# One 120-row matmul of the inverse transform becomes an 80-row and a 40-row matmul

### Which function is being tuned?

```python
x_ft = jnp.fft.rfft2(x, norm='ortho')
out = jnp.einsum('bixy,ioxy->boxy', x_ft[:, :, :M1, :M2], w.astype(x_ft.dtype))   # M1 = M2 = 20
out_ft = jnp.zeros((B, w.shape[1], H, W // 2 + 1), dtype=x_ft.dtype)
out_ft = out_ft.at[:, :, :M1, :M2].set(out)
x1 = jnp.fft.irfft2(out_ft, s=(H, W), norm='ortho')
x2 = jnp.einsum('bchw,oc->bohw', x, cw) + cb[None, :, None, None]
x = gelu(x1 + x2)
```

### What does the change do?

The second copy of the high rows is no longer loaded, and `v_rows` has 80 partitions. The constant matrix is kept as two tiles, one of 80 partitions (its high half, twice) and one of 40 (its low half), filled by one more transfer and one more copy at the start. Each of the sixteen matmuls over 120 partitions becomes one over 80 and one over 40, which accumulate into the same columns.

```diff
-        v_rows = sb("v_rows", [120, S, HB * C], F16)
+        v_rows = sb("v_rows", [80, S, HB * C], F16)
...
-        i2_hl = sb("i2_hl", [120, S], F16)
+        i2_high = sb("i2_high", [80, S], F16)
+        i2_low = sb("i2_low", [40, S], F16)
...
-        MOVES = 16 * 2
+        MOVES = 16
...
                             sp.dma_start(v_rows[k:80:KYS, :, :].rearrange("p h n -> p (h n)"),
                                          v_dram[k, :, :, :, :, :].rearrange("s y r h n -> (s y r) (h n)")).then_inc(v_moved[k % 2], 16)
-                            sp.dma_start(v_rows[80 + k:120:KYS, :, :].rearrange("p h n -> p (h n)"),
-                                         v_dram[k, 0, :, :, :, :].rearrange("y r h n -> (y r) (h n)")).then_inc(v_moved[k % 2], 16)
...
                     for r in range(16):
-                        last = nc.tensor.matmul(bank(banks + r // 8)[:, S * (r % 8):S * (r % 8 + 1)],
-                                                v_rows[:, 16 * (n % 4) + r, 128 * (n // 4):128 * (n // 4 + 1)], i2_hl[:, :],
-                                                start=False, stop=r % 8 == 7)
+                        pixels = bank(banks + r // 8)[:, S * (r % 8):S * (r % 8 + 1)]
+                        at, images = 16 * (n % 4) + r, slice(128 * (n // 4), 128 * (n // 4 + 1))
+                        nc.tensor.matmul(pixels, v_rows[:, at, images], i2_high[:, :], start=False, stop=False)
+                        last = nc.tensor.matmul(pixels, v_rows[0:40, at, images], i2_low[:, :], start=False, stop=r % 8 == 7)
```

More of the change, by code:

```diff
@@ L305, in _ @@
             sp.dma_start(start32[0:120, 400:528], ins["i1_mat"]).then_inc(consts_in, 16)
-            sp.dma_start(start32[0:120, 528:592], ins["i2_mat"]).then_inc(consts_in, 16)
+            sp.dma_start(start32[0:80, 528:592], ins["i2_mat"][0:80, :]).then_inc(consts_in, 16)
+            sp.dma_start(start32[0:40, 720:784], ins["i2_mat"][80:120, :]).then_inc(consts_in, 16)
             sp.dma_start(start32[:, 592:720], ins["identity"]).then_inc(consts_in, 16)
@@ L532, in _ @@
             split_weights_low(1)
-            dve.wait_ge(consts_in, 6 * 16)
+            dve.wait_ge(consts_in, 7 * 16)
             nc.vector.tensor_copy(f1_hl[:, :, :], start32[:, 0:80].rearrange("p (s n) -> p s n", s=2)).then_inc(fill, 1)
@@ L536, in _ @@
             nc.vector.tensor_copy(i1_hl[:, :], start32[0:120, 400:528]).then_inc(fill, 1)
-            nc.vector.tensor_copy(i2_hl[:, :], start32[0:120, 528:592]).then_inc(fill, 1)
+            nc.vector.tensor_copy(i2_high[:, :], start32[0:80, 528:592]).then_inc(fill, 1)
+            nc.vector.tensor_copy(i2_low[:, :], start32[0:40, 720:784]).then_inc(fill, 1)
             nc.vector.tensor_copy(ident[:, :], start32[:, 592:720]).then_inc(fill, 1)
@@ L551, in _ @@
                                     places[0:QB * CIN, QB:2 * QB].unsqueeze(1).to_broadcast([QB * CIN, C, QB]), ALU.mult).then_inc(fill, 1)
-            dve.wait_ge(fill, 10)
+            dve.wait_ge(fill, 11)
             nc.vector.tensor_copy(conv_all[:, :, 0, :], conv_raw).then_inc(fill, 1)
             nc.vector.tensor_copy(fc1_hl[:, :, 0, :], fc1_raw).then_inc(fill, 1)
-            dve.wait_ge(fill, 12)
+            dve.wait_ge(fill, 13)
             nc.vector.tensor_tensor(conv_all[:, :, 1, :], conv_raw, conv_all[:, :, 0, :], ALU.subtract).then_inc(fill, 1)
             nc.vector.tensor_tensor(fc1_hl[:, :, 1, :], fc1_raw, fc1_hl[:, :, 0, :], ALU.subtract).then_inc(fill, 1)
-            dve.wait_ge(fill, 14)
+            dve.wait_ge(fill, 15)
             nc.vector.tensor_copy(fc2_hl[:, 0, :], fc2_raw[:, :]).then_inc(fill, 1)
-            dve.wait_ge(fill, 15)
+            dve.wait_ge(fill, 16)
             nc.vector.tensor_tensor(fc2_hl[:, 1, :], fc2_raw[:, :], fc2_hl[:, 0, :], ALU.subtract).then_inc(fill, 1)
-            dve.wait_ge(fill, 16)
+            dve.wait_ge(fill, 17)
             dve.sem_inc(consts_ready, 1)
```

### What does the profiler show before the change?

One profiled execution on the slowest core, in us unless ns is written; L12 is line 12 of the kernel. 1 busy time (PEld: TensorE's weight loads), 2 busy tenths in 40 slices (PEclk: granted clock), 3 DMA queues, 4 the chain that ended last, 5 costly groups with the idle time before them and its releaser, 6 DMA issues. The chain is left out here.

```text
span 3437.7 us, 99677 instructions
## 1 busy us (share of the span) xinstructions
PE 2639.5 (77%) x40740; PEld 1904.3 (55%) x40740; DVE 2067.7 (60%) x3491; ACT 1820.0 (53%) x2909; POOL 279.4 (8%) x278
## 2 busy tenths in 40 slices
PE   4897988889798888878888887888546656756666
PEld 1675775467676536767753676765334434433443
DVE  4565666656565665656665565656556566566555
ACT  3465666546565654656665465656414344444435
POOL 1000000000000000000000000000003223222325
PEclk9999988789898877989897898988768667767767
DMA  6345472235547223454722355372100000000000
GB/s 179 87 104 154 93 173 80 24 87 107 152 92 173 79 23 89 102 157 91 173 80 28 83 110 151 90 165 87 34 4 1 8 9 1 7 9 8 1 4 8
DMA packets 614640, 267.01 MB, mean 78 GB/s; under 512 B 441582, under 2 KB 608742, under 8 KB 609126
## 3 DMA queue, kind: packets, MB, share of 16 engines
q1 hardware_dynamic: 614182, 260.42, 31.8%
HBM read 166.57 MB, written 93.80 MB: 76 GB/s over the span
## 5 line engine op out<-in xcount | busy, mean ns | idle before, releaser
L573 DVE TENSOR_TENSOR act_hl<-act,act_hl 128x1024 f16<-128x1024 f32 x320 | 392.1, 1225 | 81.8 <-ACT act L418 75.2
L697 PE MATMUL psum<-f_hl,pixT 128*128 128x40 f16 x8192 | 275.8, 187 | 160.5 <-DVE rows L590 73.1
L669 PE MATMUL psum<-act_hl,conv_hl 128*128 128x512 f16 x1536 | 380.9, 384 | 0.7 <-issue 0.7
L697 PEld LDWEIGHTS psum<-f_hl,pixT 128*128 128x128 f16 x8192 | 252.3, 101 | 193.0 <-issue 98.9
L678 PE MATMUL psum<-ident,act_hl 128*128 128x128 f16 x4096 | 317.4, 232 | 19.6 <-DVE pixT L577 19.6
L590 DVE TENSOR_TENSOR rows<-psum,rows 128x320 f16<-128x320 f32 x512 | 231.2, 485 | 160.6 <-ACT rows L426 158.6
L426 ACT ACTIVATE rows<-psum 128x320 f16<-128x320 f32 x512 | 207.9, 449 | 212.1 <-PE psum L697 207.3
L418 ACT ACTIVATE act<-psum,bias 128x1024 f32<-128x1024 f32 x256 | 274.3, 1111 | 63.9 <-PE psum L734 63.8
L1283 POOL TENSOR_TENSOR eg_hl<-eg,eg_hl 128x384 f16<-128x384 f32 x256 | 239.7, 937 | 658.6 <-ACT eg_hl L1323 656.2
L623 DVE TENSOR_TENSOR v_out<-psum,v_out 128x512 f16<-128x512 f32 x320 | 206.1, 686 | 135.5 <-ACT v_out L466 135.4
L678 PEld LDWEIGHTS psum<-ident,act_hl 128*128 128x128 f16 x4096 | 260.7, 105 | 35.3 <-DVE pixT L577 26.2
(11 more groups left out here) (202 smaller groups left out, 4822.5 us busy)
## 6 DMA issues: line engine op xcount, KB each, us to landing
scratch_dram<-v_out SPq DMA_DIRECT2D x160, 512.0 KB, 4.0
v_rows<-scratch_dram SPq DMA_DIRECT2D x160, 512.0 KB
v_rows<-scratch_dram SPq DMA_DIRECT2D x160, 256.0 KB
mixw<-split_weights_dram SPq DMA_DIRECT2D x64, 240.0 KB, 5.9
mixw<-split_weights_dram SPq DMA_DIRECT2D x64, 160.0 KB, 5.6
act_hl<-in_sw_dram SPq DMA_DIRECT2D x4, 1600.0 KB, 9.2
split_weights_dram<-pixT SPq DMA_DIRECT2D x2, 1600.0 KB, 11.3
split_weights_dram<-mixw SPq DMA_DIRECT2D x2, 1600.0 KB, 5.8
```

The costliest lines, as they stand in the source:

```text
L573: nc.vector.tensor_tensor(act_chunk(1, at), act_whole(n), act_chunk(0, at), ALU.subtract).then_inc(act_low, 1)
L669: last = nc.tensor.matmul(out, weights[a], data[b], start=start and n == 0, stop=stop and n == 2)
L697: last = nc.tensor.matmul(rows_bank(t)[:, TJ * j:TJ * (j + 1)], whole, f1_hl[:, s, :], start=s == 0, stop=s == 1)
```

### How fast was the old version?

| what | value |
|---|---|
| time, median of 3 runs | 3448.32 us (3436.27 to 3449.7) |
| the profiled execution's own time | 3439.49 us |
| its span | 3437.7 us |
| TensorE matmuls (PE) busy | 2639.5 us, 77% |
| TensorE weight loads (PEld) busy | 1904.3 us, 55% |
| VectorE (DVE) busy | 2067.7 us, 60% |
| ScalarE (ACT) busy | 1820.0 us, 53% |
| GpSimd (POOL) busy | 279.4 us, 8% |
| mean granted clock of TensorE | 0.826 of full speed |
| HBM read, written | 166.57 MB, 93.80 MB |
| loads into v_rows from DRAM | 160 x 512 KB and 160 x 256 KB |

### Did it help?

The edit cost 40.2% of the run time.

The kernel became 40% slower. Its median is 4824.39 us (4814.35 to 4827.47, 4 runs) beside 3442.3 us for the kernel before (4 runs); the ratio is 1.4016, with a 95% interval from 1.3977 to 1.4055. The prediction was 3560 us. The profiled execution took 4814.35 us, its span is 4812.5 us. HBM reads fell from 166.57 to 124.63 MB.

A forecast was written before the change was run, and what follows sets the result against it. The prediction took TensorE as the limit in the inverse stage and summed 3448 + 115 (doubled count) + 5 (lower clock) - 8 (transfers and stops) = 3560 us, with a range from 3515 to 3605.

The forecast's parts named there:

- TensorE is the limit in the inverse stage: Inverse stage: TensorE is busy for all 18.00 us of the window; ScalarE starts only after a chunk's last matmul.
- I expect each to cost one more such slot, whether it contracts 80 or 40 rows: Inverse stage: each of 4096 added 64-column matmuls takes about 28 ns with its weight load, whatever rows it contracts.
- The doubled count, 115 us: Inverse stage: the change doubles the small matmuls, 4096 more at 28 ns each, adding 115 us.
- The transfers, 8 us back: Loads into v_rows: a third fewer bytes shortens TensorE's 10.7 us DMA waits and perhaps 52.8 us of stops; 8 us back.
- The clock, 5 us for a few first chunks: Inverse stage at the lower clock: sixteen small matmuls take 1.06 us instead of 0.63, first chunks only; may add 5 us.
- A pair that overlaps worse than equal matmuls do: Inverse stage: the 80-row and 40-row matmuls of a pair might overlap worse than equal ones; a slower-side risk without size.

### Why was the prediction wrong?

The main cause of the result is the change of size between an 80-row and a 40-row matmul, 32 times a chunk in 256 chunks. Each change costs TensorE about 105 ns at the full clock, because the next weights aren't loaded beside the running matmul, and so many of them bring TensorE's clock down: its mean over the span was 0.826 of full speed before, 0.729 after, and 0.832 with the same count of matmuls all over 80 rows. With the very same order and count of matmuls but 80 rows in both (zeros fill up the low half), the kernel took 3534.67 us instead of 4824.39: 1290 us hang on the row count of the second matmul alone.

- **TensorE is the limit in the inverse stage: right.** ScalarE waits for the last matmul of every chunk, and its idle time before line 418 rose from 63.9 to 686.2 us.
- **"I expect each to cost one more such slot, whether it contracts 80 or 40 rows": this step failed.** The slot of 28 ns was read from a run of matmuls of one size, loads hidden behind matmuls, and carried over to a sequence that alternates. The trace after shows 134 ns from each matmul to the next. With all sixteen of 80 rows first and then all sixteen of 40 the kernel took 3592.62 us, and the 40-row ones ran as fast as the others. So the part about the size by itself holds (a second matmul costs a slot, whatever it contracts); what the slot depends on is the neighbour. With 80 and 72 rows alternating the kernel took 3556.32 us, with 80 and 64 4804.89 us (one run each).
- **The doubled count, 115 us: right in size where the sizes don't alternate.** Between the kernel before without the second load (3415.0 us) and the one with 80 rows twice (3534.67 us) lie 120 us, 29 ns for each of 4096; with each taken from the kernel before as it ran beside it (3442.4 and 3435.58 us), the difference is 126 us, 31 ns each.
- **The transfers, 8 us back: too small.** Dropping them alone gave 27 us (18 to 37). The waits that the prediction named, those for the transfers and the stops without a releaser, gave back 20, by one trace of each.
- **The clock, 5 us for a few first chunks: missed.** At the full clock the changes of size cost 8192 x 0.105 = 860 us; 1290 were lost, so some 430 us come from the lower clock. 276 of them can be seen in matmuls that the change doesn't touch: the 512-column ones of the convolution were busy 380.9 us before and 657.0 us after. The other 154 or so fit the alternating matmuls themselves, which start every 167 ns at the lower clock instead of every 134. In one inverse stage the granted clock was 0.99 in the first chunk and 0.63 in the mean of the following seven, 2.74 us for six of those matmuls instead of 1.46. TensorE counts as busy for every microsecond of both stretches; what had changed before the clock fell is that its 64-column matmuls started every 134 ns instead of every 28.
- **"A pair that overlaps worse than equal matmuls do" was named as a risk** and was the outcome, but it was given no price and the range stopped at 3605 us. In the inverse stage of the kernel before, all neighbours have 120 or 128 rows. But its trace held a warning elsewhere: in the attention block line 1202 alternates 64 and 77 rows in float32, two matmuls of each. Its two groups, and the timeline of its first sixteen beside six matmuls of 128 rows each:

```profile
L1202 PE MATMUL t_psum<-v_one,k_pos 77*128 77x130 f32 x64 | 21.4, 429 | 0.0
L1202 PE MATMUL t_psum<-v_one,k_pos 64*128 64x130 f32 x64 | 21.0, 419 | 5.4 <-ACT v_one L1341 5.4
...
2511.19 0.91 PE L1192 MATMUL t_psum<-proj,xT 128*128 128x128 f32 x6 [0.19 <-DVE q_pos L1510]
2512.77 3.39 PE L1202 MATMUL t_psum<-v_one,k_pos 64*128 64x130 f32 x16 [0.67 <-ACT v_one L1341]
```

With the last one's own 0.27 us taken off, the six stand 0.13 us apart and the sixteen 0.21, at almost the same number of columns (128 and 130) and both at a clock of 1.00. Half of the 64-row ones also start at partition 64 instead of 0, so these rows hint at a cost and don't settle it.

The sum by the runs: 3442 - 27 (transfers) + 120 (count) + 860 (changes of size at the full clock) + 430 (the lower clock, as the remainder) = 4825 us. By the same division the kernel with half the changes, two of 80 rows and two of 40 in turn (4226.94 us, one run), lost 692 us against equal sizes, 4096 x 0.104 = 426 of them at the full clock; its mean clock was 0.762.

The Trainium skill's page TensorEngine Tiling (Array Packing), under Tiling Modes, lists splits of the array of 128, 64 and 32 rows and says that changing the mode drains TensorE. The runs agree in effect: the cost appears with 64 rows and not with 72 beside 80, and it follows the number of changes. That it is the array that empties, and not another hold on the load, no run here shows apart.

### What carries over to other kernels?

Before a matmul is split, look at the row counts of its neighbours: in a dense run of small matmuls keep all of them on one side of 64 rows, or group the sizes, which here left two changes a chunk instead of 32 and took 1232 us off the time; filling a constant with zeros up to the larger size was cheaper still (1290 us off). A pitch read from equal instructions isn't a price for alternating ones: look in the whole trace for a place where the sizes alternate as they will after the change. And when a change slows a dense stretch, ask what the lower clock would cost too, with all else that runs in it: here it was 430 of the 1290 us. Last, a copy in SBUF that lets one matmul do the work of two can be worth its transfers: here it cost 27 us and saved 120 even in the best of the orders that were measured.

### What did the runs show of the hardware?

- The step between row counts: 80 beside 72 ran at 32 ns from start to start, 80 beside 64 at 134 ns. A change from 128 to 80 rows or back cost nothing that the timeline shows; the load of 80 rows ran 0.22 us ahead of its matmul. All of this is for matmuls of 64 columns on weights of 128 columns in float16 that start at partition 0.
- The price of a change was the same in three densities: 0.10 us with 2 changes a chunk, 0.104 with 16, 0.105 with 32, all at 2.4 GHz. At 1.2 GHz the alternating pitch was 167 ns, only 1.25 times that at 2.4 GHz, while the 512-column matmuls took nearly twice as long. The reason is that the change itself costs nearly the same at either level: in the kernel before, the sixteen matmuls of 120 rows at a granted clock of 0.50 start at 593.07 and the next line at 593.94, 54 ns each, so a change costs 167 - 54 = 113 ns there.

```profile
593.07 1.06 PE L734 MATMUL psum<-i_hl,v_rows 120*128 120x64 f16 x16
593.94 0.67 PE L836 MATMUL psum<-ident,rows 128*128 128x128 f32 x2
```

- Loads of unequal rows take about equal time: their means were 104 ns for 80 rows and 97 ns for 40. The Trainium skill, TensorE: Matmul & The Clock Gate, section LDWEIGHTS, has the time follow the columns and not the contraction, and these rows agree. In its section The mechanism, under packing small matmuls, the same page lets a load be pulled ahead of running matmuls where the row groups don't conflict or where it goes to the background weight buffer, and a line further down says that a load overlaps running matmuls only where the row groups differ. By that line no load over the same 80 rows would be hidden. The measurements say otherwise here and decide: those loads were hidden at a pitch of 29 ns, and those over 80 and 40 rows in turn were not. Which buffer a load went to no run here shows.
